# Weight preparation and the first layer in one block, with the first batch loaded and projected first

### What does this kernel compute?

```python
xn = layernorm(x)                                  # x: (8, 256, 256)
q, k, v = heads(xn @ Wq.T), heads(xn @ Wk.T), heads(xn @ Wv.T)
attn = softmax(causal(q @ k.T / sqrt(16)))
s = (attn @ v) @ Wo.T
hidden = fwht(silu(xn @ W1.T) * (xn @ W3.T)) / sqrt(1024)
g = silu(hidden @ W2.T)
x = x + s * g                                      # then layer 1 on this x
```

### What does the change do?

prepare_weights is gone, and its work is in the block of layer0. The loads are cut up: the two tiles of x of batch 0 and the identity come first, then the q and k weights, W2, the v and output weights, the rest in pieces. The raw weights lie in tiles that are used for something else later (in x2's later batches, in e, th and ga, in rT, ctxn, gf and sg, in rden_b). Each engine has the pieces of weight work placed in its own order between the steps of the first batch. The k projection of the first batch goes to psG instead of psM and does not wait for the q projection's split. The zeroing of k_stack and vhi on GpSimd stands behind the normalised x, vlo's at the end. Nothing in the loop over batches 1 to 6 is changed. The semaphore counts in v_hi and v_lo are raised to match (3 and 4 instead of 1 and 2), and ScalarE's and VectorE's reading of psM in qk_hi and qk_lo becomes project_out.

```diff
-    e = sb("e", [P, 4, 384])
+    early = sb("raw_gate_or_e", [P, 2048])
+    e = early[:, 0:1536].rearrange("p (q k) -> p q k", q=4)
+    th, ga = early[:, 1536:1792], early[:, 1792:2048]
+    late = sb("fold_or_gf", [P, 2048])
+    rT, ctxn, gf, sg = (late[:, 512 * i:512 * i + 512] for i in range(4))
...
+    spare = sb("raw_qk_or_lin", [P, 2, 1024])
+    raw_qk = spare[:, 0].rearrange("p (a c n) -> p a c n", a=2, c=2)
+    raw_vo = x2[:, 4:8].rearrange("p t d -> p (t d)").rearrange("p (a c n) -> p a c n", a=2, c=2)
+    raw_gate = early[:].rearrange("p (c n) -> p c n", c=2)
+    raw_lin = [spare[:, 1], spare[:, 0]]
+    raw_dn = x2[:, 8:16]
+    fold = [late[:].rearrange("p (c d) -> p c d", c=8), raw_dn]
+    mask, had = (rden_b[:].rearrange("p i h d -> p (i h d)")[:, P * i:P * i + P] for i in range(2))
...
+    psW = [psT[0], psT[1], psC, psF]
...
+    first_batch = lambda b: isinstance(b.n, int) and b.n == 0
+    project_out = lambda a, i: psG if i == 1 and first_batch(a) else psM
...
-        drive(sp, restack, step)
+        def loads():
+            qkvo = args["qkvoT"].rearrange("a (c p) n -> p a c n", p=P)
+            up = args["upT"].rearrange("a (c p) n -> p a c n", p=P)
+            x = args["x"].rearrange("(i p) d -> p i d", p=P)
+            sp.dma_start(x2[:, 0:2], x[:, 0:2]).then_inc(start_in, 16)
+            sp.dma_start(t["ident"][:], args["ident"]).then_inc(start_in, 16)
+            sp.dma_start(raw_qk, qkvo[:, 0:2]).then_inc(qk_in, 16)
+            sp.dma_start(raw_dn, args["W2T"].rearrange("(c p) d -> p c d", p=P)).then_inc(dn_in, 16)
+            sp.dma_start(raw_vo, qkvo[:, 2:4]).then_inc(mid_in, 16)
+            sp.dma_start(had, args["hadamard"]).then_inc(mid_in, 16)
+            sp.dma_start(mask, args["mask"]).then_inc(mid_in, 16)
+            sp.dma_start(raw_gate, up[:, 0]).then_inc(gate_in, 16)
+            sp.dma_start(raw_lin[0], up[:, 1, 0]).then_inc(lin_in, 16)
+            sp.dma_start(x2[:, 2:4], x[:, 2:4]).then_inc(x_in, 16)
+            sp.wait_ge(wlo_dve, QK_LO)
+            sp.wait_ge(lin_in, 16)
+            sp.dma_start(raw_lin[1], up[:, 1, 1]).then_inc(lin_in, 16)
+
+        def rest_of_x():
+            x = args["x"].rearrange("(i p) d -> p i d", p=P)
+            sp.wait_ge(x_in, 16)
+            sp.wait_ge(whi_ok, VO_HI)
+            sp.wait_ge(wlo_pool, VO_LO)
+            sp.wait_ge(folded, 6)
+            sp.dma_start(x2[:, 4:16], x[:, 4:16]).then_inc(x_in, 16)
+
+        def prepare(a):
+            loads()
+            sp.wait_ge(zeroed, 2)
+            restack(a)
+            rest_of_x()
+
+        drive(sp, prepare, step)
...
+        def rotate():
+            pe.wait_ge(folded, 6)
+            pe.wait_ge(mid_in, 48)
+            for i in range(4):
+                pe.matmul(psW[i][:], had, pair(fold[0], i), start=True, stop=True).then_inc(rotated, 1)
+
         def x_turn(a):
+            if first_batch(a):
+                pe.wait_ge(start_in, 32)
...
-            pe.wait_ge(xlo_ok if i == 0 else plo_ok[0], a.n + 1)
+            if first_batch(a) and i == 0:
+                pe.wait_ge(wlo_dve, QK_LO)
+            pe.wait_ge(xlo_ok if i == 0 or first_batch(a) else plo_ok[0], a.n + 1)
...
         def scores(b, h):
             wait(pe, exp_ok, 16 * b.n + h - 1)
+            if first_batch(b) and h == 0:
+                pe.wait_ge(whi_ok, ONES_HI)
...
         def e_turn(b, h):
             pe.wait_ge(exp_ok, 16 * b.n + h + 1)
             wait(pe, eTlo_ok, 16 * b.n + h - 1)
+            if first_batch(b) and h == 0:
+                pe.wait_ge(wlo_dve, DN_LO + 3)
...
         def up(b, j):
             wait(pe, hid_ok, 8 * b.n + j)
+            if first_batch(b) and j == 0:
+                pe.wait_ge(plo_ok[1], 1)
+                pe.wait_ge(wlo_dve, GATE_LO)
+                pe.wait_ge(wlo_pool, LIN_LO + 1)
...
             x_turn(a)
             proj_qk(a, 0)
             proj_qk(a, 1)
+            rotate()
...
+        def lin_hi(c):
+            act.wait_ge(lin_in, 16 * c + 16)
+            act.activation(w["up_hi"][:, 1, c], raw_lin[c], ACT.Copy).then_inc(whi_ok, 1)
+
         def prepare(a):
+            act.wait_ge(qk_in, 16)
+            act.activation(flat4(w["hi"][:, 0:2]), flat4(raw_qk), ACT.Copy).then_inc(whi_ok, 1)
             x_hi(a)
+            act.wait_ge(mid_in, 48)
+            act.activation(flat4(w["hi"][:, 2:4]), flat4(raw_vo), ACT.Copy).then_inc(whi_ok, 1)
+            act.activation(t["ident_r"][:], t["ident"][:], ACT.Copy).then_inc(whi_ok, 1)
+            act.activation(t["mask_r"][:], mask, ACT.Copy).then_inc(whi_ok, 1)
             qk_hi(a, 0)
+            act.wait_ge(gate_in, 16)
+            act.activation(w["up_hi"][:, 0].rearrange("p c n -> p (c n)"), raw_gate.rearrange("p c n -> p (c n)"), ACT.Copy).then_inc(whi_ok, 1)
             qk_hi(a, 1)
+            lin_hi(0)
+            lin_hi(1)
+            for i in range(4):
+                act.wait_ge(rotated, i + 1)
+                act.activation(pair(w["dn_hi"], i), psW[i][:], ACT.Copy, scale=1.0 / 32.0).then_inc(whi_ok, 1)
...
+        def qk_weights_lo():
+            dve.wait_ge(whi_ok, QK_HI)
+            dve.tensor_tensor(flat4(w["lo"][:, 0:2]), flat4(raw_qk), flat4(w["hi"][:, 0:2].bitcast(F32)), ALU.subtract).then_inc(wlo_dve, 1)
+
+        def gate_weights_lo():
+            flat = lambda z: z.rearrange("p c n -> p (c n)")
+            dve.wait_ge(whi_ok, GATE_HI)
+            dve.tensor_tensor(flat(w["up_lo"][:, 0]), flat(raw_gate), flat(w["up_hi"][:, 0].bitcast(F32)), ALU.subtract).then_inc(wlo_dve, 1)
+
+        def down_weights_lo():
+            for i in range(4):
+                dve.wait_ge(whi_ok, DN_HI + i)
+                dve.scalar_tensor_tensor(pair(w["dn_lo"], i), psW[i][:], 1.0 / 32.0, pair(w["dn_hi"].bitcast(F32), i), ALU.mult, ALU.subtract).then_inc(wlo_dve, 1)
+
+        def fold_down(n, k):
+
+            src, dst, half = fold[(n + 1) % 2], fold[n % 2], 2 ** n
+            if n == 0:
+                dve.wait_ge(dn_in, 16)
+            wait(dve, folded, 2 * n)
+            s = src.rearrange("p (a two b) d -> p a two (b d)", two=2, b=half)
+            d = dst.rearrange("p (a two b) d -> p a two (b d)", two=2, b=half)
+            dve.tensor_tensor(d[:, :, k], s[:, :, 0], s[:, :, 1], ALU.subtract if k else ALU.add).then_inc(folded, 1)
...
         def prepare(a):
             x_stats(a)
             x_norm(a)
+            qk_weights_lo()
             x_lo(a)
+            fold_down(0, 0)
+            fold_down(0, 1)
             qk_lo(a, 0)
+            fold_down(1, 0)
             qk_lo(a, 1)
+            fold_down(1, 1)
+            fold_down(2, 0)
+            fold_down(2, 1)
+            gate_weights_lo()
...
+                if first_batch(b) and h == 0:
+                    down_weights_lo()
+                if first_batch(b) and h == 15:
+                    dve.wait_ge(x_in, 32)
...
+        def lin_lo(c):
+            pool.wait_ge(whi_ok, LIN_HI + c)
+            pool.tensor_tensor(w["up_lo"][:, 1, c], raw_lin[c], w["up_hi"][:, 1, c].bitcast(F32), ALU.subtract).then_inc(wlo_pool, 1)
+
         def prepare(a):
+            pool.memset(t["neg_half"][:], -0.5).then_inc(zeroed, 1)
+            for stack in qst:
+                pool.memset(stack[:].bitcast(F32), 0.0)
+            pool.wait_ge(zeroed, 1)
             deviation(a)
+            pool.wait_ge(xn_ok, 2)
+            pool.memset(kst[:].bitcast(F32), 0.0).then_inc(zeroed, 1)
             pool.memset(vhi[:].bitcast(F32), 0.0).then_inc(zeroed, 1)
+            pool.wait_ge(whi_ok, VO_HI)
+            pool.tensor_tensor(flat4(w["lo"][:, 2:4]), flat4(raw_vo), flat4(w["hi"][:, 2:4].bitcast(F32)), ALU.subtract).then_inc(wlo_pool, 1)
+            lin_lo(0)
+            lin_lo(1)
             pool.memset(vlo[:].bitcast(F32), 0.0).then_inc(zeroed, 1)
...
-                prepare_weights(nc, c, t, w, x2, args)
-            with ExitStack() as c:
-                layer0(nc, c, t, x2, x2_dram, w)
+                layer0(nc, c, t, x2, x2_dram, w, args)
```

More of the change, by code:

```diff
@@ L39, in wait, with layer0 @@
     eng.wait_ge(sem, value)
-def layer0(nc, ctx, t, x2, x2_dram, w):
+def layer0(nc, ctx, t, x2, x2_dram, w, args):
     D, S, NB, NH = 256, 256, 8, 16
@@ L74, in layer0 @@
     rden_b = sb("rden_b", [P, 2, NH, 16])
-    e = sb("e", [P, 4, 384])
+    early = sb("raw_gate_or_e", [P, 2048])
[3 more added lines that the diff above has]
+    rT, ctxn, gf, sg = (late[:, 512 * i:512 * i + 512] for i in range(4))
     eThi = sb("eThi", [P, 4, 384], F32R)
     eTlo = sb("eTlo", [P, 4, 384], F32R)
-    rT = sb("rT", [P, 512])
-    ctxn = sb("ctxn", [P, 512])
     cxhi = sb("cxhi", [P, 2, S], F32R)
     cxlo = sb("cxlo", [P, 2, S], F32R)
-    th = sb("th", [P, S])
-    ga = sb("ga", [P, S])
     hid = sb("hid", [P, S])
@@ L86, in layer0 @@
     hlo = sb("hlo", [P, 2, S], F32R)
-    gf = sb("gf", [P, 512])
-    sg = sb("sg", [P, 512])
+    spare = sb("raw_qk_or_lin", [P, 2, 1024])
[6 more added lines that the diff above has]
```

(30 more changed lines are left out.)

### What does the profiler show before the change?

The page is one execution under the profiler, slowest core; times in us unless marked ns, Lnnn a source line. Parts: engine busy times, 40 slices in busy tenths (PEclk is TensorE's granted clock), DMA queues, the critical chain, the costliest instruction groups (busy, mean ns, idle before and its releaser), DMA issues. The chain is left out here.

```text
span 1342.7 us, 27082 instructions
## 1 busy us (share of the span) xinstructions
PE 1199.9 (89%) x8306; PEld 1089.2 (81%) x8307; DVE 939.0 (70%) x2167; ACT 773.4 (58%) x2225; POOL 607.7 (45%) x485
## 2 busy tenths in 40 slices
PE   1599999999999469799999996999999999999995
PEld 0499999999999347699999985888887888888885
DVE  6366666666766488577777774777778767777776
ACT  2265655656656226444444443777777777777773
POOL 6111111111111224466666653677667767776622
PEclk9799999999999679799999998999999999999998
DMA  5220220220220670366566685433233332222200
GB/s 193 79 62 20 86 83 21 71 87 25 61 87 9 218 284 0 124 179 179 178 176 175 180 149 128 123 56 63 40 59 60 59 43 33 41 40 40 48 17 32
DMA packets 96854, 121.12 MB, mean 90 GB/s; under 512 B 14336, under 2 KB 84608, under 8 KB 96768
## 3 DMA queue, kind: packets, MB, share of 16 engines
q1 hardware_dynamic: 68592, 77.59, 17.5%
q0 software_dynamic: 26112, 40.39, 17.2%
q10 hardware_dynamic: 2064, 2.10, 0.4%
HBM read 84.12 MB, written 35.91 MB: 89 GB/s over the span
## 5 line engine op out<-in xcount | busy, mean ns | idle before, releaser
L1417 POOL DMA_INDIRECT x<-y_scratch,slots x128 | 205.5, 1606 | 30.9 <-issue 28.4
L1198 POOL DMA_INDIRECT xg<-xn_scratch,ids x160 | 153.0, 956 | 106.9 <-DVE hid_r L1263 93.2
L583 POOL TENSOR_TENSOR hlo<-hid,hhi 128x256 fp32r<-128x256 f32 x64 | 47.2, 738 | 338.3 <-ACT hhi L394 338.3
L1220 PE MATMUL psGr<-xT,wgu 128*128 128x128 f32 x1280 | 172.3, 278 | 3.5 <-issue 2.5
L1220 PEld LDWEIGHTS psGr<-xT,wgu 128*128 128x128 f32 x1280 | 157.0, 193 | 5.3 <-issue 3.2
L1412 POOL TENSOR_TENSOR vals_lo<-vals,vals_hi 128x512 fp32r<-128x512 f32 x64 | 99.8, 1559 | 100.6 <-ACT vals_hi L1551 100.6
L1525 ACT ACTIVATE e<-psS,negmax 128x256 f32<-128x256 f32 x256 | 117.8, 472 | 44.2 <-DVE negmax L1597 44.2
L377 ACT ACTIVATE e<-psS,negmax 128x128 f32<-128x128 f32 x128 | 47.1, 368 | 161.1 <-DVE negmax L488 157.3
L1597 DVE TENSOR_REDUCE negmax<-psS 128x2 f32<-128x512 f32 x128 | 87.7, 690 | 34.9 <-PE psS L694 33.3
L1240 ACT ACTIVATE xT<-psXr 128x256 f32<-128x256 f32 x160 | 61.5, 384 | 70.9 <-PE psXr L1211 70.3
L1229 PE MATMUL psDr<-expert_w,hid_r 128*128 x320 | 97.1, 385 | 0.5 <-DVE hid_r L1263 0.5
(11 more groups left out here) (274 smaller groups left out, 4280.3 us busy)
## 6 DMA issues: line engine op xcount, KB each, us to landing
y_scratch<-y SPq DMA_DIRECT2D x160, 128.0 KB
expert_w<-in_experts SPq DMA_DIRECT2D x4, 3072.0 KB, 24.3
scratch_or_raw<-in_heads SPq DMA_DIRECT2D x16, 512.0 KB, 3.6
q_stack<-qk_scratch SPq DMA_DIRECT2D x96, 64.0 KB, 2.4
k_stack<-qk_scratch SPq DMA_DIRECT2D x96, 64.0 KB, 2.3
qk_scratch<-qch SPq DMA_DIRECT2D x8, 512.0 KB, 2.9
qk_scratch<-kch SPq DMA_DIRECT2D x8, 512.0 KB, 3.2
xg<-xn_scratch,ids POOLq DMA_INDIRECT x160, 3.1
```

What stands on the lines that cost most here:

```text
L1198: pool.indirect_dma_start(xg[:, n % RING], None, routed["xn_dram"], bass.IndirectOffsetOnAxis(ap=ids[:, n:n + 1], axis=0)).then_inc(gather ...
L1220: m = pe.matmul(psG[b.k % 2][:, P * j:P * (j + 1)], wgu[:, b.k % 2, 256 * c + P * j:256 * c + P * (j + 1)], xT[:, b.k % 2, c * P:(c + 1) * ...
L1417: pool.indirect_dma_start(f[:, tile], None, routed["y_dram"], bass.IndirectOffsetOnAxis(ap=routed["slots"][:, tile, k:k + 1], axis=0), com ...
```

### How fast was the old version?

| | |
|---|---|
| median of three runs | 1347.29 us |
| the profiled execution | 1344.51 us, its span 1342.7 us |
| busy in the span | TensorE 1199.9 us (89%), VectorE 939.0, ScalarE 773.4, GpSimd 607.7 |
| from issue to landing, in the first block | raw_dn 5.6 us (1024 KB), raw_qkvo 7.2 (1024 KB), raw_up 11.9 (2048 KB), x 16.7 (2048 KB) |
| first instruction of layer0 on VectorE | 25.82 us |
| transposes of the first batch on TensorE | 36.28 us |
| twelve matmuls of its q projection | 38.81 to 41.73 us |
| first scores | 54.86 us |

### What was expected?

Until the first scores one dependency chain, not engine throughput, was taken as the bound. Scores at 36.7 instead of 54.9 us gain 18.2 us, less about 2 us in the first heads: net 16 to 17, 1330.5 us, range 1320 to 1337.

### What happened to the run time?

Run time went down by 1.8%.

| | before | after |
|---|---|---|
| median | 1346.90 us (4 runs, 1345.06 to 1348.14) | 1322.14 us (4 runs, 1320.27 to 1323.81) |
| span of the profiled execution | 1342.7 us | 1318.4 us |
| first work of batch 0 on VectorE | 25.82 us | 3.81 us |
| xn ended | 36.22 us | 6.82 us |
| last split of k ended | 46.18 us | 17.51 us |

The kernel is faster: ratio 0.9817 of the time before, 95% interval 0.9804 to 0.9829. The first scores come 25.0 us earlier and the last of layer 0 23.1 us earlier, so the remaining heads gave back 1.9 us. Layer 1's scores begin 22.1 us earlier, and the spans differ by 24.3 us.

A forecast was written before the change was run, and what follows sets the result against it.

The forecast's parts named there:

- the side case: VectorE's folds slip through between GpSimd's operations: the k split ends near 20 us and the time is about 1322 us.
- the likeliest one: Folds wait beside GpSimd's memsets and splits: k split near 28 us, first scores at 36.7, time 1330.5 us.
- a chain that passes straight to the end: Until the first scores at 54.9 us, one chain; their gain, less the first heads' loss, comes off the end.
- xn had waited for the memsets: In the old kernel xn took 8.2 us because both memsets, 7.9 us together, ran first; now it goes ahead.
- The times of the first steps: At batch 0's start: xn done near 6 us, transposes near 7, x's low part near 8.5, k projection near 15.
- the first heads would lose about 2 us: Remaining folds, the gate's split and four splits of dn on VectorE cost the first heads about 2 us.
- GpSimd's memsets would hold up the folds: Three folds ahead of the k split wait during GpSimd's 16 us of memsets and splits: split near 28, not 16.
- the old 8.7 us: From the k split's end to the first scores it takes 8.7 us, as before, giving scores at 36.7 us.
- The strongest way to a slower kernel: VectorE's eight SBUF pieces, ahead of the rotation, each wait some 4 us: scores near 60, time about 1353 us.

### Why the prediction held, and which term of it was wrong

The prediction was 1330.5 us with a range of 1320 to 1337, and named about 1322 us as the time if the folds slipped through between GpSimd's operations. The measured 1322.14 us lies in the range, at the side case rather than at the likeliest one, and it got there in part by luck: two errors worked against each other, as said below.

**The main cause.** Up to the first scores the kernel is one chain, and the change starts it 22.0 us earlier (first work on batch 0 at 3.81 instead of 25.82 us) and takes 7.5 us of waiting out of xn, the normalised x (0.73 instead of 8.20 us), so that xn is done 29.4 us earlier. Of these, 0.7 are lost by the end of k's split and 3.7 behind it. The first scores come at 29.9 instead of 54.9 us, 25.0 earlier, and the end 24.8 us earlier. Three runs show the parts. With x loaded last again the changed kernel's first scores came 12.0 us later and it lost 12.4 us. With the zeroing put ahead of xn again it lost 5.1 us. The old kernel with nothing but xn put ahead of the zeroing gained 8.2 us (5.9 to 10.5), and its first scores came 6.3 us earlier. What is left over, some 8 us (25.0 less 12.0 and 5.2 at the first scores), is put down to the end of the separate block with its weight work; no run took that alone, and the parts need not add up. The trace of the kernel before shows what that block ended with:

```profile
18.87 6.62 POOL L686 TENSOR_TENSOR up_lo<-raw_up,up_hi 128x2048 fp32r<-128x2048 f32 x1 [2.11 <-ACT up_hi L673]
```

All of x had landed at 21.1 us, GpSimd's last split ended at 25.49, and batch 0 began at 25.82. So the block ended with weight work and not with the load of x.

**What held.** That the time until the first scores is a chain that passes straight to the end: a run whose folds were held back, so that the scores came 11.9 us later, lost 11.0 us. (The likeliest sum had the end of that chain wrong; see below.) That xn had waited for the memsets and would no longer: shown in both directions. The times of the first steps: xn was expected near 6 us, its transposes near 7, x's low part near 8.5 and the k projection's end near 15; they were 6.8, 7.0 (start), 9.4 and 14.9. That the first heads would lose about 2 us to the rest of the weight work: 1.9 us by the end of layer 0's scores.

**What failed: that GpSimd's memsets would hold up the folds.** The prediction took it that an operation of VectorE on SBUF (the adds and subtracts that fold W2, and the splits) waits while GpSimd works, for memsets and splits alike, and so put the last split of k at 28 us. It ended at 17.5. The two rows of the kernel before behind that step were of different kinds: a fold (two inputs from SBUF) beside a split of GpSimd, which reads SBUF, 5.5 us instead of 1.2; and xn (a TENSOR_SCALAR with one input) beside memsets, 8.2 us. Neither showed a two-input operation beside a memset. In the changed kernel three of those, ahead of the k split, run beside memsets at 1.2 us each; they do not slip through between GpSimd's operations, they run at the same time. With the same zeros written by copies that read SBUF, two folds took 5.13 us instead of 2.36. The Trainium skill, page SBUF — State Buffer, section Who interferes with whom, states it: a VectorE instruction with two SBUF inputs contends with a GpSimd instruction that reads SBUF, not with one that only writes it. The same section of the Trainium skill's page has it that `tensor_scalar` can enter a two-port mode, when its operands meet the conditions, and that an instruction in such a mode contends with GpSimd. By that rule the folds run through the memsets and xn may not; the traces agree on both (1.2 us each beside memsets, 8.20 and 6.07 us for xn); the mode that xn ran in is not in the profile. Had the step been made by kinds of operation, the folds ahead of the k split would have met 2.4 us of GpSimd work that reads SBUF, not the whole row.

**What was missed the other way: how the chain ends.** From the end of the k split to the first scores the prediction took the old 8.7 us, the way through DRAM in which q and k are restacked by head; it was 12.4. In the kernel before the scores began when the last piece of k had landed (54.81 and 54.86 us). In the changed kernel the rotation of W2 (its matmuls with the Hadamard matrix) stands ahead of the scores in TensorE's order, which the prediction counted only in its slowest case. It could begin only at 25.3 us, when the last two folds, 6.53 us beside GpSimd's splits, were done, and the scores began where it ended, at 29.88 us, while the last piece of k had landed at 28.76. In four variants of the changed kernel, too (the zeroing ahead of xn again, the folds held back, x loaded last, the zeros copied), the scores began directly behind the rotation, 0.8 to 5.1 us after k had landed. So the last waits on this path were those for the folds and the rotation, not the one for q and k.

The restacking was late as well, though by itself that cost nothing here: from the k split's end to the landing it took 11.3 us instead of 8.6. The split of q was done at 14.5 us, but its store stood behind the last weight load in the queue's order and was issued at 16.3. The q and k stores then took 5.1 and 5.2 us instead of 2.9 and 3.2, with that load issued 0.5 us ahead of the first; in the run with the folds held back, whose q store began 14 us after that load, they took 2.9 and 3.2 again, and so they did with x loaded last and with the zeroing ahead of xn. With the stores as fast as before the scores would still have stood behind the rotation.

So the k split was off by 10.5 us and the stretch behind it by 3.7 the other way, which is the 6.8 us between the scores' expected 36.7 and measured 29.9 us. What remains to the 8.4 us of the total is of the size of the spread between runs (1320.3 to 1323.8). The side case of 1322 us fits by the same cancelling: it took the k split at 20 us (17.5 measured) and the old 8.7 us behind it. Had the stretch behind the k split kept its 8.7 us, the time would have been about 1318 us, an estimate from 1322.1 less 3.7, and outside the range.

The strongest way to a slower kernel, that each of VectorE's eight SBUF pieces waits for a GpSimd operation of some 4 us and all of them hold up the rotation, did not happen. Only seven of them stand ahead of the rotation, for it does not wait for the gate's split. Of the eight, four ran beside memsets alone and one began ahead of GpSimd's split; none of these waited. Of the three others one waited 0.8 us, and the last two folds together 4.1.

### What carries over to other kernels?

Read a wait between VectorE and GpSimd by the kinds of both operations, not by the engines: a row that shows one pair says nothing of another pair. In a start-up chain put what the first batch needs first in every queue and look for cheap filler (zeroing) that begins just ahead of a critical small operation; one wait in the old kernel was worth 8.2 us of 1345 (5.9 to 10.5). When a chain is shortened, ask again what stands beside and ahead of its tail: here a rotation that used to be done stood in front of the first scores and decided when they began, and the stores met a load where there used to be none.

### What did the runs show of the hardware?

- A memset of GpSimd and an operation of VectorE with two inputs from SBUF ran side by side at full speed (1.23 us beside 1.81 us), but a TENSOR_SCALAR that began 0.07 us after a memset waited through that one and the next, which followed without a gap: two such operations took 6.07 us in one kernel and 8.20 in another for 0.73 us of work. Of the 8.20 the first took 7.89 and the second 0.39, so it got no turn between the two memsets.
- Two-input operations of both engines took turns instead: the two folds from 18.68 us ran between and after the two splits of up_lo, and each split took 3.0 us, where it took 2.34 with no fold beside it.
- The same twelve matmuls took 2.93 or 1.68 us, by whether the granted clock had risen from 1.2 to 2.4 GHz when they began; a chain shortened by 7.5 us gave back 1.25 of them in this way. From the start of the rotation to the scores behind it, eight matmuls, it took 4.61 us at a mean granted clock of 0.67 and 6.06 at 0.51.
- The 512 KB store of q to DRAM took 5.1 us in the two kernels in which a 512 KB load had been issued 0.5 us before it, and 2.9 us in four others with no load in flight.
